# Splitting the last expert's row addition into two column halves ahead of the final layer norm

## The diff under test

The last expert's results are fetched in two halves of 1024 columns. `yrows` is read as rows of half the length, with a second table of indices `cidx2` (2 times the index, plus the half). The first half is fetched for all eight tiles once column groups 0 and 1 are stored, into the space of the gathered rows, and added during group 3, one addition behind each block. The second half goes into the space of the hidden columns `H0`, once all additions of the first half and all stores are done. Each half has eight slots in place of three shared ones. Each addition puts out its row sums (`accum_out`), and the separate row sums go; ScalarE squares halves. VectorE adds five tiles' second halves, makes the statistics of the first four tiles, adds the other three, scales four tiles, makes the other statistics and scales two; ScalarE scales the last two. The cut diff:

```diff
@@ -224,6 +228,11 @@
         def cb_use(e, t):
 
             return (8 * e + t) // 3 + 1
+
+        cidx2 = maskb[:, 0:32].bitcast(I32)
+
+        def tail_slot(half, t):
+            return ar(XR0 + t * 1024, 1024) if half == 0 else ar(H0 + t * 1024, 1024)
 
         def cslot(e, t):
             return (8 * e + t) % 3
...
@@ -296,7 +305,10 @@
                         for r in regs:
                             E.free_register(r)
                 for idx, tt in enumerate(SEQ):
-                    E.wait_ge(s_ln, NT + idx + 1)
+                    if idx < 6:
+                        E.wait_ge(s_ln, NT + idx + 1)
+                    else:
+                        E.wait_ge(s_lnb, idx - 5)
                     E.dma_start(out=d_out[tt * 128:(tt + 1) * 128, :], in_=st_tile(tt)
                                 ).then_inc(s_out, 16)
                 E.wait_ge(s_out, 16 * NT)
...
@@ -427,8 +439,20 @@
                             for t in ((4, 5, 6), (7,))[g]:
                                 fetch_rows(e + 1, t)
                         load_w2(8 + e * 4 + g + 2)
-                for t in range(8):
-                    fetch_y(NE - 1, t)
+                last_y2 = E.alloc_register("last_y2")
+                E.reg_mov(last_y2, 4 * CAP - 1)
+                E.wait_ge(s_tr[1], 8 * NE)
+                for half in range(2):
+                    if half == 1:
+                        E.wait_ge(s_half[0], 8)
+                    for i in range(8):
+                        E.wait_ge(s_y[i], 16 * (4 * (NE - 1) + 2 + 2 * half))
+                    for t in SEQ:
+                        E.indirect_dma_start(
+                            out=tail_slot(half, t), out_offset=None, in_=d_y.rearrange("r (h c) -> (r h) c", h=2),
+                            in_offset=bass.IndirectOffsetOnAxis(
+                                ap=cidx2[:, half * 8 + t:half * 8 + t + 1].bitcast(U32), axis=0),
+                            bounds_check=last_y2, oob_is_err=False).then_inc(s_tail[t], 16)
 
             @block.tensor
             def _(E):
...
@@ -637,8 +661,12 @@
                 def ln_stats(n, g):
 
                     c = 4 * g
-                    E.wait_ge(s_sq, NT * n + 4 * (g + 1))
-                    E.drain()
+                    E.wait_ge(s_sq, NT * (n + n) + 4 * (g + 1))
+                    E.drain()
+                    if n == 1:
+                        for a, b in ((32 + c, c), (40 + c, 8 + c)):
+                            E.tensor_add(stv[:, a:a + 4], stv[:, a:a + 4], stv[:, b:b + 4])
+                        E.drain()
                     mean, var, t = stv[:, 48 + c:52 + c], stv[:, 56 + c:60 + c], stv[:, 64 + c:68 + c]
                     rstd, nb = stv[:, 72 + c:76 + c], stv[:, 80 + c:84 + c]
                     E.tensor_scalar(mean, stv[:, 32 + c:36 + c], 1.0 / H, None, op0=ALU.mult)
...
@@ -662,7 +690,7 @@
                     E.tensor_mul(rstd, rstd, t)
                     E.drain()
                     E.scalar_tensor_tensor(out=nb, in0=mean, scalar=-1.0, in1=rstd, op0=ALU.mult, op1=ALU.mult)
-                    E.drain()
+                    E.drain().then_inc(s_nb, 1)
 
                 for i in range(STEPS + LAG + 1):
                     j = i - LAG - 1
...
@@ -770,6 +798,10 @@
                     E.tensor_scalar(ge, mk, -32768.0, 32768.0, op0=ALU.mult, op1=ALU.add)
                     E.drain()
                     E.tensor_add(cidx[:], cp, ge)
+                    E.drain()
+                    for half in range(2):
+                        E.tensor_scalar(cidx2[:, half * 8:half * 8 + 8], te(cidx[:])[:, :, NE - 1], 2, half,
+                                        op0=ALU.mult, op1=ALU.add)
                     E.tensor_scalar(pos.bitcast(I32), cpi, 127, 7, op0=ALU.bitwise_and,
                                     op1=ALU.logical_shift_left)
                     E.drain()
...
@@ -838,6 +870,16 @@
                     E.scalar_tensor_tensor(out=st_tile(t), in0=ar(CB0 + cslot(e, t) * H, H),
                                            scalar=comb[:, t * 16 + e:t * 16 + e + 1], in1=st_tile(t),
                                            op0=ALU.mult, op1=ALU.add).then_inc(s_comb, 1)
+
+                def add_half(half, idx):
+
+                    t = SEQ[idx]
+                    dst = st_tile(t)[:, half * 1024:half * 1024 + 1024]
+                    E.wait_ge(s_tail[t], 16 * (half + 1))
+                    E.scalar_tensor_tensor(out=dst, in0=tail_slot(half, t),
+                                           scalar=comb[:, t * 16 + NE - 1:t * 16 + NE], in1=dst, op0=ALU.mult,
+                                           op1=ALU.add, accum_out=stv[:, 32 * half + idx:32 * half + idx + 1]
+                                           ).then_inc(s_half[half], 1)
 
                 E.wait_ge(s_ln, NT)
                 choose()
...
@@ -875,17 +917,24 @@
                                 E.tensor_copy(yslot(i), m2_bank(n)).then_inc(s_m2ev[0], 1)
                             if turn_after(g, i) is not None:
                                 turned(e + 1, turn_after(g, i))
-                for t in range(8):
-                    combine(NE - 1, t)
-                E.drain()
-                for idx in range(8):
-                    ln_sum(idx)
-                for g in range(2):
-                    ln_stats(1, g)
-                    for idx in range(4 * g, 4 * g + 4):
-                        tt = SEQ[idx]
-                        E.tensor_scalar(st_tile(tt), st_tile(tt), stv[:, 48 + idx:49 + idx], stv[:, 72 + idx:73 + idx],
-                                        op0=ALU.subtract, op1=ALU.mult).then_inc(s_ln, 1)
+                            if e == NE - 1 and g == 3:
+                                add_half(0, i)
+
+                def normal(idx):
+                    tt = SEQ[idx]
+                    E.tensor_scalar(st_tile(tt), st_tile(tt), stv[:, 48 + idx:49 + idx], stv[:, 72 + idx:73 + idx],
+                                    op0=ALU.subtract, op1=ALU.mult).then_inc(s_ln, 1)
+
+                for idx in range(5):
+                    add_half(1, idx)
+                ln_stats(1, 0)
+                for idx in range(5, 8):
+                    add_half(1, idx)
+                for idx in range(4):
+                    normal(idx)
+                ln_stats(1, 1)
+                for idx in range(4, 6):
+                    normal(idx)
 
             @block.scalar
             def _(E):
...
@@ -902,26 +951,30 @@
                         E.activation(p_buf(i)[:, lo:hi], s_psum(i)[:, lo:hi], AF.Exp,
                                      bias=stv[:, 8 + i % 8:9 + i % 8], scale=SCALE).then_inc(s_exp, 1)
 
-                def ln_squares(n, g):
+                def ln_squares(g):
                     for idx in range(4 * g, 4 * g + 4):
                         tt = SEQ[idx]
-                        if n == 0:
-                            E.wait_ge(s_pvev, 8 * (NH - 1) + idx + 1)
-                        else:
-                            E.wait_ge(s_comb, 8 * (NE - 1) + tt + 1)
+                        E.wait_ge(s_pvev, 8 * (NH - 1) + idx + 1)
                         if idx > 0:
-                            E.wait_ge(s_sq, NT * n + idx)
-                        E.activation(junk(n), st_tile(tt), AF.Square, accum_out=stv[:, 40 + idx:41 + idx]
+                            E.wait_ge(s_sq, idx)
+                        E.activation(junk(0), st_tile(tt), AF.Square, accum_out=stv[:, 40 + idx:41 + idx]
                                      ).then_inc(s_sq, 1)
+
+                def half_squares(half, idx):
+                    E.wait_ge(s_half[half], idx + 1)
+                    E.wait_ge(s_sq, NT * (1 + half) + idx)
+                    c = 8 + 32 * half + idx
+                    E.activation(junk(1), st_tile(SEQ[idx])[:, half * 1024:half * 1024 + 1024], AF.Square,
+                                 accum_out=stv[:, c:c + 1]).then_inc(s_sq, 1)
 
                 def ln_std(n, g):
                     E.wait_ge(s_var, 2 * n + g + 1)
                     E.activation(stv[:, 88 + 4 * g:92 + 4 * g], stv[:, 56 + 4 * g:60 + 4 * g], AF.Sqrt
                                  ).then_inc(s_std, 1)
 
-                ln_squares(0, 0)
+                ln_squares(0)
                 ln_std(0, 0)
-                ln_squares(0, 1)
+                ln_squares(1)
                 ln_std(0, 1)
                 for idx, tt in enumerate(SEQ):
                     E.wait_ge(s_cast, idx + 1)
...
@@ -965,10 +1018,17 @@
                                 E.activation(yslot(i), m2_bank(n), AF.Copy).then_inc(s_m2ev[1], 1)
                             if turn_after(g, i) is not None:
                                 turned(e + 1, turn_after(g, i))
-                ln_squares(1, 0)
-                ln_std(1, 0)
-                ln_squares(1, 1)
-                ln_std(1, 1)
+                for idx in range(8):
+                    half_squares(0, idx)
+                for g in range(2):
+                    for idx in range(4 * g, 4 * g + 4):
```

(13 more changed lines are left out.)

## The computation

```python
x = layernorm(x + attention(x))              # 4 x 2048 rows of 2048
scores = softmax(x @ gate_w.T)
topk_w, topk_ids = top_k(scores, 6)          # 6 of 16 experts for a row
out = 0
for e in range(16):
    out = out + combine[:, e, None] * swiglu(x, w13[e], w2[e])   # combine is 0 where e isn't chosen
out = out + swiglu(x, sw13, sw2)             # the shared expert
x = layernorm(x + out)                       # mean and variance over the 2048 columns, eps 1e-5
```

## Baseline

| what | value |
|---|---|
| time, median of three | 2996.71 us (2986.89 to 2996.84) |
| the profiled execution | 3000.42 us, span 2998.6 us (core 0, the slowest) |
| spans of the eight cores | 2957.8 to 2998.6 us |
| busy share of the span | PE 82%, DVE 39%, ACT 24%, POOL 19% |
| TensorE, 2930 to 2999 us | no instruction |
| DVE busy, 2940 to 2960 and 2960 to 2980 us | 17.40 and 18.85 us of 20 |
| DMA share, 2980 to 2999 us | 0.90, 373 GB/s |

### One profiled run, no edit

One profiled execution on the slowest core, in us unless ns is written; L12 is line 12 of the kernel. 1 busy time (PEld: TensorE's weight loads), 2 busy tenths in 40 slices (PEclk: granted clock), 3 DMA queues, 4 the chain that ended last, 5 costly groups with the idle time before them and its releaser, 6 DMA issues. The chain is left out here.

```text
span 2998.6 us, 52354 instructions; the slowest of 8 cores (2957.8 to 2998.6 us)
## 1 busy us (share of the span) xinstructions
PE 2457.3 (82%) x22745; PEld 1705.4 (57%) x22869; DVE 1163.8 (39%) x1699; ACT 706.3 (24%) x1022; POOL 561.6 (19%) x611
## 2 busy tenths in 40 slices
PE   3566569999998988878788898888989899888990
PEld 1333334444457657567575676757666585756760
DVE  3677741120222333343333434333243333334246
ACT  2455530000102221212212122221222212121212
POOL 1221003300001122131121212112121221212101
PEclk7798779999999999999999999999999987889995
DMA  9999896744449899899999999999898997989853
GB/s 242 228 229 229 153 207 120 160 84 87 84 75 174 163 180 182 167 186 165 179 171 170 188 174 173 180 174 180 162 195 165 181 173 151 174 154 190 160 124 138
DMA packets 291688, 500.18 MB, mean 167 GB/s; under 512 B 206209, under 2 KB 235265, under 8 KB 250754
## 3 DMA queue, kind: packets, MB, share of 16 engines
q0 software_dynamic: 79344, 361.97, 67.2%
q1 hardware_dynamic: 211106, 134.39, 17.8%
q10 hardware_dynamic: 1008, 0.46, 0.1%
HBM read 799.67 MB, written 88.17 MB: 296 GB/s over the span
## 5 line engine op out<-in xcount | busy, mean ns | idle before, releaser
L517 PE MATMUL pb_big<-xt,wb 128*128 128x0 bf16 (+1 forms) x12643 | 1320.5, 269 | 174.8 <-issue 66.4
L517 PEld LDWEIGHTS pb_big<-xt,wb 128*128 128x128 bf16 x12672 | 1046.0, 102 | 384.1 <-DMA wb<-w13t 67.9
L532 PE MATMUL pb_big<-ws,arena 128*128 128x0 bf16 (+1 forms) x4215 | 569.2, 280 | 61.8 <-DVE arena L812 45.2
L812 DVE TENSOR_TENSOR arena<-sg,pb_big 128x512 bf16<-128x512 f32 x396 | 254.1, 683 | 754.9 <-PE pb_big L517 754.9
L938 ACT ACTIVATE sg<-pb_big 128x512 f32<-128x512 f32 x396 | 214.9, 595 | 1344.5 <-PE pb_big L517 1036.3
L532 PEld LDWEIGHTS pb_big<-ws,arena 128*128 128x128 bf16 x4224 | 268.3, 98 | 317.0 <-DVE arena L812 48.5
L838 DVE SCALAR_TENSOR_TENSOR stream<-arena,comb,stream 128x2048 f32<-128x2048 bf16 x128 | 300.3, 2350 | 328.2 <-DMA arena<-yrows,cidx 328.2
L532 PE MATMUL pb_small<-ws,arena 128*128 128x0 bf16 (+1 forms) x2104 | 280.1, 275 | 25.1 <-DVE arena L812 16.3
L325 POOL DMA_DIRECT2D wb<-w13t x176 | 98.5, 560 | 802.0 <-PE pb_big L517 795.1
L945 ACT ACTIVATE xt<-pbtB 128x1024 bf16<-128x1024 bf16 x128 | 131.0, 1023 | 400.9 <-PE pbtB L546 346.1
L532 PEld LDWEIGHTS pb_small<-ws,arena 128*128 128x128 bf16 x2112 | 133.2, 98 | 145.8 <-DVE arena L812 17.6
(11 more groups left out here) (112 smaller groups left out, 1105.5 us busy)
## 6 DMA issues: line engine op xcount, KB each, us to landing
wb<-w13t POOLq DMA_DIRECT2D x176, 1024.0 KB
ws<-w2t POOLq DMA_DIRECT2D x64, 1408.0 KB, 12.0
yrows<-arena SPq DMA_DIRECT2D x512, 128.0 KB
wb<-sw13t POOLq DMA_DIRECT2D x22, 1024.0 KB
wb<-xk SPq DMA_DIRECT2D x16, 1024.0 KB, 6.0
wb<-xv SPq DMA_DIRECT2D x16, 1024.0 KB, 8.5
ws<-sw2t POOLq DMA_DIRECT2D x8, 1408.0 KB, 10.2
stream<-xmy SPq DMA_DIRECT2D x8, 1024.0 KB, 8.2
```

Source lines behind the costliest of these rows:

```text
L517: ins = E.matmul(dst, wbuf[:, part * 2048 + hc * 128: part * 2048 + (hc + 1) * 128], rhs, start=(hc == 0), stop=(hc == 15), skip_group_che ...
L532: ins = E.matmul(dst, ar(H0 + ici * 1024 + t * 128, 128), rhs, start=(ici == 0), stop=(ici == IC - 1), skip_group_check=True)
L812: ins = E.tensor_mul(hcol(k, half), sgs[half][:], pbs[2 + half][:, 0:512])
```

## A guess before measuring

The prediction took a serial chain of fetches, additions, row sums, statistics and scaling behind the last product as the bound; first scaling ending at 2954 us, 22 us before 2976.17 us, brings 2996.7 to about 2974.5 us, range 2963 to 2985 us.

## On the chip

Faster: a run takes 0.72% less time than it did.

The changed kernel takes 2974.76 us (median), the kernel before in the same runs 2993.62 us. The ratio is 0.9928 with a 95% interval of 0.9902 to 0.9954: 0.7% faster, about 21.5 us. The medians are over all ten runs of each kernel and the ratio leaves the slow ones out; without those the medians are 2992.7 and 2970.6 us. The predicted time was 2974.5 us, in a range of 2963 to 2985 us.

The account below looks back on a forecast made before the run.

Parts of the forecast that it names:

- the time from there to the end stays: Output stores at the kernel's end: the last 22.4 us, from first store to end of span, taken as kept.
- The row sums leave the chain: Serial chain behind the last product: the separate row sums are removed, 17.64 us.
- the strongest way to a loss: Group 3: summed half additions take 2.3 us, late fetches delay evictions, half 1 starts 20 us later; about 3003 us; slower 0.04.
- The second half's fetches would start 2.5 us later: Behind group 3's last eviction: about four early additions spill, so these fetches start near 2932 instead of 2929.50 us.
- Successive fetches would start 2.2 us apart: Second half's fetches: spacing taken as 2.2 us; gain 15 us at 3.2 us a fetch, 26 us at 1.3 us.
- the 22 us in the sum: Tail stretch from the second half's first fetch, near 2932 us, to the first scaling's end at 2954 us.
- The early half was to take half of each addition out of the chain: Additions behind the last product: half moves among group 3's evictions, each addition falling from 2.29 to about 1.15 us.

Follow-up runs that it names:

- the halved kernel: The changed kernel with its last-product blocks stored to fixed addresses, empty blocks too; tail end 77.8 us behind the last weight load, ratio 1.0409 to the kernel before.
- the row sums alone: Kernel before with fixed-address stores, last expert's additions putting out row sums, separate sums removed, slots and order kept; tail end 90.9 us against 101.4 us in its base.
- no halves: Changed kernel with fixed-address stores, all eight full-row fetches behind the last store, own slots, order and joined sums kept; tail end 82.8 us against 77.8 us.

## Looking back

### Why the prediction was right

The prediction said that the kernel ends about 22 us earlier because the first output store comes 22 us earlier, and that the time from there to the end stays. The time fell by a ratio of 0.9928 [0.9902, 0.9954], 21.5 us, to 2974.76 us against 2974.5 us foretold. On the mean of eight cores the first output store moved from 76.5 to 53.6 us behind the last weight load, 22.9 us, and the rest took 23.3 us before and 22.8 us after.

The main cause is the chain on VectorE and ScalarE between the last addition and the first output store, the row sums first of all. With nothing but the sums put out by the additions, and blocks stored to fixed addresses in both kernels, the tail shortened by 10.5 us (101.4 to 90.9 us). Own slots for all eight fetches, additions in the order of the norm and statistics of four tiles ahead of the last three additions gave 8.1 us more (to 82.8 us). The early column half gave the last 5.0 us (to 77.8 us). Put back alone in the changed kernel, again with fixed addresses, the separate sums cost 14.5 us (77.8 to 92.3 us). Which share of the 8.1 us is the slots and which the order no run measured alone, but the traces give a reading. With the sums put out by the additions and all else as before, VectorE waited about 2.4 us in all for fetches between the eight additions, and 6.3 us for ScalarE's squares behind the last one. With own slots and the norm's order both waits are gone, and the statistics, 2.8 us, fit in where VectorE had waited for fetches.

Point by point:

- The row sums leave the chain, 17.64 us: the mechanism holds, and an addition with its sum costs nothing more that can be seen (2.35 us with the sum and without, and 0.08 us for the accumulator read). What the prediction named as the strongest way to a loss, half additions as slow as full ones because of the sum, did not come: they took 1.28 us. The Trainium skill (Vector Engine (DVE) Microarchitecture Reference, Points that are easy to get wrong) says that this form of instruction halves its throughput when it has two SBUF sources that are not bf16. Here one source is bf16 and the other float32, and the 2.35 us show no halving beside the 2.2 us of a row sum over one source of the same length; no run here has the case that the page warns of. As a part of the whole the sums are worth 10.5 us put in alone and 14.5 us taken out alone, not 17.64 us, because ScalarE's squares stood right behind them in the one case and the stores of the first four tiles covered part of them in the other.
- The second half's fetches would start 2.5 us later than the fetches before: measured 6.1 us (29.5 to 35.6 us). On cores 0 to 3 it was the early additions, 3.6 us (28.9 to 32.5 us). The prediction had four of the eight spill behind the last eviction; two did, and the others, between the evictions on VectorE, helped to push the last eviction from 25.6 to 29.8 us, though the last product ended only 0.5 us later. On cores 4 to 7 TensorE also stood still in the empty blocks of column group 2 during the early fetches and just behind them, for which the prediction had no term, and the mean start was 38.7 us; the first output store came 20.0 us earlier there, and 25.8 us on cores 0 to 3. This term was too small by 3.6 us.
- Successive fetches would start 2.2 us apart, between 1.3 us alone and 3.2 us beside additions: measured 1.36 us (9.5 us for seven steps). Half additions of 1.28 us leave VectorE partly idle between them, and hardly delay the issue. From the first of these fetches to the first output store it took 18.0 us instead of the 22 us in the sum. This term was too large by 4.0 us, and the two errors cancelled. The closeness of 2974.5 us to 2974.76 us is partly that luck, and partly that of the medians: the kernel before stood at 2996.71 us when the forecast was made and at 2993.62 us in the comparison.
- The early half was to take half of each addition out of the chain: it did, but that is worth little. With fixed addresses it took 8.2 us out of the time between first late fetch and first output store (26.1 to 17.9 us, without and with the halves) and started that stretch 3.5 us later (33.4 to 36.9 us). Nearly all of that delay lies on the three cores on which TensorE stood still in the halved kernel (32.3 to 40.6 us); on the other five it was 34.0 to 34.7 us.

### What to carry to other kernels

Where the last stage is a chain over tiles behind the last product, look for the reductions that an instruction already in the chain can put out, and then at the engine that stands right behind it: here ScalarE's squares took over at once, and held up the statistics for 6.3 us until the tiles were added in the order in which the norm uses them. Work put under the last products is worth only what it shortens the chain, less what it delays the last product and its eviction: here 8.2 us less 3.5 us. A final store that is bound by DMA (8 MB in 22.5 us) moves with the first tile that is ready, as long as the next tiles come at least as fast as it drains them, 2.8 us a tile.

### What the runs showed of the hardware

TensorE can stand still while indirect fetches run beside its products, with the profile showing nothing that it waits for. Behind the last weight load such gaps of 0.4 to 3.6 us stood on 10 of 24 cores in the changed kernel and in the same with fixed stores, with the row sums joined or separate. They came during the early fetches or just behind them, nearly all in blocks of width 0, on one core also in the full block that followed. In the kernels without early fetches (before, before with fixed stores, the row sums alone, no halves) they stood there on none of 32.

The gaps are not the change's alone, though. In the output products of the earlier experts the seven profiled executions, that of the kernel before among them, show 66 gaps of over 0.4 us of the same kind, and each of them lies within an indirect fetch of the next expert's rows (from its issue to its landing, or to 1.5 us behind the issue's end where no landing is recorded), though only about a fifth of these matmuls do. And in each execution all gaps, early and late, lie on the cores of one die: cores 4 to 7 in the kernel after, cores 0 to 3 in the six others.

The first line is from the kernel before, core 0, in an earlier expert. The next four are TensorE's on core 4 of the kernel after, and then the two full blocks behind the gaps. The last two are from core 0 of the kernel after, which had no gap: the four empty blocks of group 2 (x44) took 1.24 us, and the two full blocks behind them 4.91 us in place of 6.98 us.

```profile
1348.42 0.19 PE L532 MATMUL pb_small<-ws,arena 128*128 128x0 bf16 x2 [0.57 <-issue]
...
2903.93 0.16 PE L556 MATMUL pb_big<-ws,arena 128*128 128x0 bf16 x1 [0.75 <-issue]
2904.89 0.16 PE L556 MATMUL pb_big<-ws,arena 128*128 128x0 bf16 x1 [0.80 <-issue]
2905.73 0.16 PE L556 MATMUL pb_big<-ws,arena 128*128 128x0 bf16 x1 [0.68 <-issue]
2906.81 0.17 PE L556 MATMUL pb_big<-ws,arena 128*128 128x0 bf16 x1 [0.92 <-issue]
...
2908.13 6.98 PE L556 MATMUL pb_small<-ws,arena 128*128 128x0 bf16 x22
...
2878.08 1.24 PE L556 MATMUL pb_big<-ws,arena 128*128 128x0 bf16 x44
...
2879.19 4.91 PE L556 MATMUL pb_small<-ws,arena 128*128 128x0 bf16 x22
```

The gaps cost twice. In core 4's busy times by stretch (first three lines; us of the stretch, busy us and instructions of each engine, granted clock, DMA share, GB/s) TensorE is busy for 1.84 of 6.00 us in the gaps, and in the next 4.50 us, most of the two full blocks, the granted clock is 0.52, the lower of its two levels. On core 0 (last line) it stayed at 1.00 over the same two blocks.

```profile
2902.00:2908.00 6.00, 1.84 (x42) 1.32 (x41) 0.00 (x0) 0.60 (x1) 2.28 (x3) 0.79 0.29 93
2908.00:2912.50 4.50, 4.48 (x15) 1.68 (x15) 1.29 (x2) 1.09 (x2) 0.00 (x0) 0.52 0.00 0
2912.50:2920.20 7.70, 7.70 (x55) 3.73 (x53) 5.77 (x9) 0.90 (x2) 0.00 (x0) 1.00 0.15 51
...
2879.20:2884.00 4.80, 4.80 (x28) 2.20 (x26) 2.87 (x6) 0.76 (x2) 0.15 (x1) 1.00 0.49 104
```

What holds TensorE up there stays open; the traces show only that it comes with indirect fetches, and on one die at a time.

An indirect fetch takes GpSimd about 1.0 us to issue alone, up to 3.10 us beside additions of 2.35 us (core 4 of the kernel before with fixed stores), and mostly 1.0 to 1.4 us, at most 1.55 us, in the second half beside half additions of 1.28 us. The Trainium skill (SBUF — State Buffer, Who interferes with whom) says that a VectorE instruction with two SBUF inputs contends with a GpSimd instruction that reads SBUF. The durations agree with that in direction; no run here separates reads from writes.

Storing the blocks that no token fills was dearer than I thought: 38 MB more on the stores' queue (172.15 against 134.39 MB) and a time 4.0% longer [3.1%, 4.9%]. The DMA engines were already busy for 0.9 or more in 24 of 40 slices, but that this is the reason isn't shown. In the traces most of the added time stands at one place: on the mean of eight cores the last weight load comes 112 us later, and the 17 waits of TensorE at the experts' first products for which the profile names no releaser grow from 66 to 155 us. These lines (us in total, times, longest us) are from core 0 of the kernel before and core 6 of the same with fixed stores, the slowest cores.

```profile
PE pb_big L517 <- issue: 66.4, 18, 4.6
PE pb_big L511 <- issue: 196.1, 17, 20.5
```
